# A graph network on one core: another form of the exponential unit in the node stream, and a last edge chunk of two tiles

## The edit

Two things change.

The stream's four exponential units per tick (elu of a matmul's result y plus bias b). Before: ScalarE writes e = exp(y + b), VectorE writes m = min(e, 1) - 1, and VectorE writes max(y + b, m), with y read from PSUM. After: ScalarE writes e = exp(y + b) and r = relu(y + b), both from PSUM, and VectorE writes min(e, 1) + r, both read from SBUF. That is elu plus 1; the 1 is taken out again in the bias of the next layer (`b_up`, which is b less the column sums of the root weights), in the copies that go to tables (bias `minus`, -1) and in the bias of the node network (`bn2s`, with -0.5 in place of +0.5). The layer passes keep their own units as they were.

The 25th chunk. In the edge pass and in each hop, the transposes, matmuls, ScalarE units, scans and row operations of that chunk work on 256 edges in place of 512. The gathers had two tiles for it already, and its transfers to the tables keep their width.

In the graphs that set the order, the durations of these steps are set accordingly (`part` is 0.5 for the 25th chunk, 1 for others).

```diff
@@ -129,6 +130,8 @@
             pe.wait_ge(summed, 1)
             pe.matmul(ps[:, 0, 0:D], w3t[:].rearrange("k t i -> k (t i)"), wlin[:], start=True, stop=True)
             pe.matmul(ps[:, 1, 0:1], bd2[:], ones[:], start=True, stop=True)
+            for l in range(1, LAYERS):
+                pe.matmul(ps[:, 1, l + 3:l + 4], root[:, l, :], ones[:], start=True, stop=True)
             for k in range(2):
                 pe.matmul(ps[:, 1, k + 1:k + 2], wn1[:, 1, k * P:(k + 1) * P], bm3[:], start=True, stop=True)
...
@@ -402,8 +409,8 @@
             add("A_h", k, "act", 0.6, ("A_t", k), ("A_l1", p), ("A_p1", p))
             add("A_l0", k, "pe", 0.9, ("A_h", k))
             add("A_e0", k, "act", 0.7, ("A_l0", k))
-            add("A_m0", k, "dve", 0.43, ("A_e0", k))
-            add("A_h0", k, "dve", 0.75, ("A_m0", k))
+            add("A_r0", k, "act", 0.6, ("A_l0", k))
+            add("A_h0", k, "dve", 0.69, ("A_e0", k), ("A_r0", k))
             if s.source("A", k):
                 add("A_w0", k, "sp", 0.06, ("A_xn", k), seen=2.6)
                 add("A_p1", k, "pe", 0.5, ("A_h0", k), ("B_k3", k), ("A_k2", p))
...
@@ -658,17 +665,17 @@
     narrow = s.ps["C"][:, P:2 * P]
     sigmoid = {"bias": w["half"][:], "scale": 0.5}
     if s.tap:
-        tap("A", 1, "A_p1", s.ps["T"][:])
-        tap("A", 2, "A_p2", s.ps["T"][:])
-        tap("B", 3, "B_p3", s.ps["T"][:])
+        tap("A", 1, "A_p1", s.ps["T"][:], bias=w["minus"][:])
+        tap("A", 2, "A_p2", s.ps["T"][:], bias=w["minus"][:])
+        tap("B", 3, "B_p3", s.ps["T"][:], bias=w["minus"][:])
         tap("C", 4, "C_g1", narrow)
         tap("C", 5, "C_g2", narrow, **sigmoid)
         tap("C", 6, "C_p6", narrow, **sigmoid)
         tap("E", 9, "E_xn", b["E_o"][:], scale=ALPHA)
     step("A_h", b["A_h"][:], ACT.Relu, ("A_t", 0), ("A_l1", 1), ("A_p1", 1))
     for st, l in (("A", 0), ("A", 1), ("B", 2), ("B", 3)):
-        step(f"{st}_e{l}", b[st + "_ex"][:], ACT.Exp, (f"{st}_l{l}", 0),
-             bias=w["b_rel"][:, l:l + 1])
+        step(f"{st}_e{l}", b[st + "_ex"][:], ACT.Exp, (f"{st}_l{l}", 0), bias=w["b_up"][:, l:l + 1])
+        step(f"{st}_r{l}", b[st + "_m"][:], ACT.Relu, (f"{st}_l{l}", 0), bias=w["b_up"][:, l:l + 1])
     step("C_h", b["C_h"][:], ACT.Relu, ("C_t", 0))
     step("C_s1", b["C_s"][:], ACT.Tanh, ("C_g1", 0), n=P, bias=w["iso_b1"][:], scale=0.5)
     step("C_s2", b["C_u"][:], ACT.Tanh, ("C_g2", 0), n=P, bias=w["iso_b2"][:], scale=0.25)
@@ -676,7 +683,7 @@
     step("D_h", b["D_h"][:], ACT.Relu, ("D_t", 0))
     step("D_ra", b["D_n"][:, 0, :], ACT.Relu, ("D_na", 0), ("D_up", 1), bias=w["bn1"][:, 0:1])
     step("D_rb", b["D_n"][:, 1, :], ACT.Relu, ("D_nb", 0), bias=w["bn1"][:, 1:2])
-    step("D_u", b["D_h"][:], ACT.Identity, ("D_up", 0), bias=w["bn2h"][:])
+    step("D_u", b["D_h"][:], ACT.Identity, ("D_up", 0), bias=w["bn2s"][:])
     return steps
 
 
@@ -746,11 +753,9 @@
         steps[what] = step
 
     def elu(stage, l, ex, m, to, *freed):
-        simple(f"{stage}_m{l}", lambda j: dve.tensor_scalar(m[:], ex[:], 1.0, -1.0, ALU.min, ALU.add),
-               (f"{stage}_e{l}", 0))
-        simple(f"{stage}_h{l}",
-               lambda j: dve.scalar_tensor_tensor(out=to[:], in0=s.ps[stage][:], scalar=w["b_rel"][:, l:l + 1], in1=m[:],
-                                                op0=ALU.add, op1=ALU.max), (f"{stage}_m{l}", 0), *freed)
+        simple(f"{stage}_h{l}", lambda j: dve.scalar_tensor_tensor(out=to[:], in0=ex[:], scalar=1.0, in1=m[:],
+                                                                   op0=ALU.min, op1=ALU.add),
+               (f"{stage}_e{l}", 0), (f"{stage}_r{l}", 0), *freed)
 
     norm("A", b["A_x"], None)
     elu("A", 0, b["A_ex"], b["A_m"], b["A_h"])
@@ -786,6 +791,11 @@
 def tiles_in(c):
 
     return [t for t in range(TPC) if (c * TPC + t) * P < E]
+
+
+def filled(c):
+
+    return len(tiles_in(c)) * P
 
 
 def arrived(q, n):
@@ -2078,7 +2088,7 @@
             def turn(what, made, src):
                 def step(q):
                     made(q)
-                    for t in range(TPC):
+                    for t in tiles_in(q):
                         e = slice(t * P, (t + 1) * P)
                         ins = pe.transpose(bank(q)[:, e], src(q)[:, e], w["ident"][:])
                     steps.mark(what, ins)
@@ -2092,15 +2102,17 @@
 
                 def step(q):
                     wait(pe, made, q)
-                    pe.matmul(bank(q)[:], w1, rhs(q), start=True, stop=False)
-                    steps.mark(what, pe.matmul(bank(q)[:], w2, YT[:, span_of(q)], start=False, stop=True))
+                    pe.matmul(bank(q)[:, 0:filled(q)], w1, rhs(q)[:, 0:filled(q)], start=True, stop=False)
+                    steps.mark(what, pe.matmul(bank(q)[:, 0:filled(q)], w2, YT[:, span_of(q, 0, filled(q))], start=False,
+                                               stop=True))
                 return step
 
             def halves(what, made, wt, src, cols):
                 def step(q):
                     wait(pe, made, q)
                     for k in range(2):
-                        ins = pe.matmul(bank(q)[:], wt[:, k, cols], src(q)[:, k, :], start=k == 0, stop=k == 1)
+                        ins = pe.matmul(bank(q)[:, 0:filled(q)], wt[:, k, cols], src(q)[:, k, 0:filled(q)], start=k == 0,
+                                        stop=k == 1)
                     steps.mark(what, ins)
                 return step
 
@@ -2126,7 +2138,7 @@
                     wait(act, made, q)
                     if freed:
                         wait(act, freed[0], q - freed[1])
-                    steps.mark(what, act.activation(to(q), bank(q)[:], func, **kw))
+                    steps.mark(what, act.activation(to(q)[:, 0:filled(q)], bank(q)[:, 0:filled(q)], func, **kw))
                 return run
 
             A = lambda k: lambda q: mA[q % EA][:, k, :]
@@ -2151,7 +2163,8 @@
                 wait(dve, "en", q - 1)
                 if not q:
                     dve.wait_ge(zeroed, 1)
-                steps.mark("run", dve.tensor_tensor_scan(mB[q % EB][:, 0, :], follows[:, span_of(q)], bank(q)[:],
+                steps.mark("run", dve.tensor_tensor_scan(mB[q % EB][:, 0, 0:filled(q)], follows[:, span_of(q, 0, filled(q))],
+                                                         bank(q)[:, 0:filled(q)],
                                                          end[(q - 1) % 2][:], ALU.mult, ALU.add))
 
...
@@ -2167,7 +2180,8 @@
             def add_h(q):
                 wait(dve, "tx", q)
                 dve.wait_ge(r_in[q % ER], 16 * (q // ER + 1))
-                steps.mark("xa", dve.tensor_tensor(hr[q % ER][:], bank(q)[:], hr[q % ER][:], ALU.add))
+                steps.mark("xa", dve.tensor_tensor(hr[q % ER][:, 0:filled(q)], bank(q)[:, 0:filled(q)],
+                                                  hr[q % ER][:, 0:filled(q)], ALU.add))
 
             def add_x(q):
                 wait(dve, "xa", q)
@@ -2288,7 +2302,7 @@
         @block.tensor
         def _(pe):
             def turn(q, src):
-                for t in range(TPC):
+                for t in tiles_in(q % NCH):
                     e = slice(t * P, (t + 1) * P)
                     ins = pe.transpose(bank(q)[:, e], src[:, e], w["ident"][:])
                 return ins
@@ -2315,7 +2329,9 @@
                 wait(dve, "run", q - 1)
                 wait(dve, "tx", q - HA)
                 before = agg[(q - 1) % HA][:, CH - 1:CH]
-                steps.mark("run", dve.tensor_tensor_scan(agg[q % HA][:], follows[:, span_of(q % NCH)], bank(q)[:], before,
+                n = filled(q % NCH)
+                steps.mark("run", dve.tensor_tensor_scan(agg[q % HA][:, 0:n], follows[:, span_of(q % NCH, 0, n)],
+                                                         bank(q)[:, 0:n], before,
                                                          ALU.mult, ALU.add))
 
             def mixed(q):
@@ -2326,7 +2342,7 @@
                     wait(dve, "o", p)
                 elif p >= 0:
                     dve.wait_ge(row_out[p % HR], 16 * (p // HR + 1))
-                for t in range(TPC):
+                for t in tiles_in(c):
                     e, k = slice(t * D, (t + 1) * D), c * TPC + t
                     ins = dve.scalar_tensor_tensor(out=rows[q % HR][:, e], in0=bank(q)[:, e], scalar=g["mix"][:, k:k + 1],
                                                    in1=YT[:, span_of(c, t, D)], op0=ALU.mult, op1=ALU.add)
```

More of the change, by code:

```diff
@@ L62, in load_weights @@
     root, rel = tile("root", [P, LAYERS, D]), tile("rel", [P, LAYERS, D])
-    b_rel = tile("b_rel", [P, LAYERS])
+    b_rel, b_up = tile("b_rel", [P, LAYERS]), tile("b_up", [P, LAYERS])
     w1, wlin = tile("w1", [P, HG]), tile("wlin", [HG, D])
@@ L76, in load_weights @@
     ones, half, ident = tile("ones", [P, 1]), tile("half", [P, 1]), tile("ident", [P, P])
+    minus, bn2s = tile("minus", [P, 1]), tile("bn2s", [P, 1])
     bz = tile("bz", [P, 1])
@@ L142, in _ @@
```

(48 more changed lines are left out.)

## The program it belongs to

```python
def _L0_gnn_ref(...):
    for l in range(4):
        agg = segment_sum(X[src], dst) * inv_deg
        X = elu(agg @ Ws_rel[l] + bs_rel[l] + X @ Ws_root[l])
...
def _L2_gnn_ref(...):      # edge network, then node network
    h = relu(concat(x[row], x[col]) @ Wm1 + bm1)
    h = relu(h @ Wm2 + bm2)
    agg = segment_sum(h @ Wm3 + bm3, col) / clip(count, 1)
    return x + relu(concat(x, agg) @ Wn1 + bn1) @ Wn2 + bn2
...
def _L3_gnn_ref(h, norm, src, dst):
    for _ in range(10):
        h = segment_sum((h * norm)[src], dst) * norm * 0.9 + h0 * 0.1
...
for net in (_L0_gnn_ref, _L1_gnn_ref, _L2_gnn_ref, _L3_gnn_ref):
    x = x + net(maximum(layernorm(x), 0), ...)
```

## Where the time went without the edit

| | before |
|---|---|
| median of 3 runs | 4052.75 us (4045.76 to 4053.01) |
| the profiled execution's own time | 4053.3 us |
| its span | 4051.5 us |
| TensorE busy | 3145.7 us, 78% |
| VectorE busy | 2938.6 us, 73% |
| ScalarE busy | 2540.5 us, 63% |
| GpSimd busy | 2507.0 us, 62% |
| granted TensorE clock, mean | 0.896 |

### Profiler output for the unedited kernel

How to read it: one execution, slowest core, us unless ns; L and a number is a source line. 1 busy time by engine, 2 the same in 40 slices (tenths; PEclk the granted TensorE clock), 3 DMA queues, 4 the chain that set the end, 5 groups by cost and what they waited for, 6 DMA issues and landing times. The chain is left out here.

```text
span 4051.5 us, 53955 instructions
## 1 busy us (share of the span) xinstructions
PE 3145.7 (78%) x14556; PEld 1876.2 (46%) x14556; DVE 2938.6 (73%) x9351; ACT 2540.5 (63%) x5183; POOL 2507.0 (62%) x2398
## 2 busy tenths in 40 slices
PE   4788887668999987788749997777878787878730
PEld 1455554334555564455524443454444454455420
DVE  6777777966776776787764445888888888888850
ACT  1577776698777755677724444577767766667510
POOL 2687652287676685677633313676676667667676
PEclk9899998889999997899879998899999989988865
DMA  2233344334454452223413332333343333334321
GB/s 79 68 112 106 107 121 169 116 102 147 149 160 141 145 178 78 56 60 105 143 61 108 110 97 80 111 115 118 110 125 109 111 117 113 107 112 125 96 78 41
DMA packets 277343, 444.18 MB, mean 110 GB/s; under 512 B 68133, under 2 KB 105175, under 8 KB 276786
## 3 DMA queue, kind: packets, MB, share of 16 engines
q1 hardware_dynamic: 204850, 321.10, 23.4%
q0 software_dynamic: 72192, 119.64, 11.7%
HBM read 222.39 MB, written 219.37 MB: 109 GB/s over the span
## 5 line engine op out<-in xcount | busy, mean ns | idle before, releaser
L2270 POOL DMA_INDIRECT hop_V<-hop_table,g_row x980 | 996.7, 1017 | 435.1 <-issue 291.2
L1509 POOL DMA_INDIRECT layer_V<-table,g_row x294 | 299.0, 1017 | 138.6 <-issue 84.3
L1805 POOL DMA_INDIRECT gcn_V<-table,g_row x294 | 302.9, 1030 | 119.3 <-issue 97.4
L2318 DVE TENSOR_TENSOR_SCAN hop_agg<-g_follows,hop_agg,hop_ps 128x512 f32<-128x512 uint8 x250 | 317.9, 1272 | 46.7 <-PE hop_ps L2293 46.6
L2331 DVE SCALAR_TENSOR_TENSOR hop_rows<-hop_ps,g_mix,YT 128x128 f32<-128x128 f32 x1000 | 278.5, 343 | 80.4 <-PE hop_ps L2293 79.8
L643 ACT ACTIVATE all_A_xn<-all_A_x,all_L_nm,all_L_rs 128x128 f32<-128x128 f32 x492 | 202.0, 482 | 143.4 <-DVE all_L_nm L734 143.4
L2293 PE MATMUL hop_ps<-w_ident,hop_V 128*128 128x128 f32 x1000 | 173.6, 304 | 131.7 <-DMA hop_V<-hop_table,g_row 130.9
L2293 PE MATMUL hop_ps<-w_ident,hop_agg 128*128 128x128 f32 x1000 | 179.2, 310 | 67.5 <-DVE hop_agg L2318 67.1
L643 ACT ACTIVATE all_D_xn<-all_C_out,all_L_nm,all_L_rs 128x128 f32<-128x128 f32 x492 | 201.3, 482 | 23.4 <-DVE all_L_nm L734 23.4
L2293 PEld LDWEIGHTS hop_ps<-w_ident,hop_V 128*128 128x128 f32 x1000 | 126.7, 154 | 188.7 <-DMA hop_V<-hop_table,g_row 172.3
L643 ACT ACTIVATE all_E_o<-all_D_out,all_L_nm,all_L_rs 128x128 f32<-128x128 f32 x492 | 201.8, 487 | 6.1 <-DVE all_L_nm L734 6.1
(11 more groups left out here) (550 smaller groups left out, 9668.9 us busy)
## 6 DMA issues: line engine op xcount, KB each, us to landing
hop_table<-hop_rows SPq DMA_DIRECT2D x225, 256.0 KB
layer_mean<-mean SPq DMA_DIRECT2D x100, 256.0 KB, 3.0
all_A_x<-in_x SPq DMA_DIRECT2D x98, 256.0 KB, 2.9
out<-all_E_o SPq DMA_DIRECT2D x98, 256.0 KB
table<-pre_all_tap SPq DMA_DIRECT2D x75, 256.0 KB
table<-layer_em SPq DMA_DIRECT2D x75, 256.0 KB, 2.4
hop_V<-hop_table,g_row POOLq DMA_INDIRECT x980
hop_table<-pre_all_tap SPq DMA_DIRECT2D x50, 256.0 KB
```

The source lines that it names most:

```text
L1509: pool.indirect_dma_start(V[q % LV][:, t * D:(t + 1) * D], None, T[l], bass.IndirectOffsetOnAxis(index[:, k:k + 1], 0), bounds_check=slots ...
L1805: pool.indirect_dma_start(V[q % GV][:, t * HG:(t + 1) * HG], None, T[4 + p], bass.IndirectOffsetOnAxis(g["row"][:, k:k + 1], 0), bounds_ch ...
L2270: pool.indirect_dma_start(V[q % HV][:, t * D:(t + 1) * D], None, table(p), bass.IndirectOffsetOnAxis(g["row"][:, k:k + 1], 0), bounds_chec ...
L2318: steps.mark("run", dve.tensor_tensor_scan(agg[q % HA][:], follows[:, span_of(q % NCH)], bank(q)[:], before, ALU.mult, ALU.add))
```

## Timing with the edit

The kernel needs nearly the same time, 0.41% more.

| | before | after |
|---|---|---|
| median (6 runs each) | 4051.08 us | 4067.27 us |
| lowest to highest | 4044.64 to 4053.02 us | 4060.88 to 4068.72 us |
| span of the profiled execution | 4051.5 us | 4065.7 us |
| ratio after / before, 95% interval | | 1.0041 (1.0029 to 1.0053) |

The kernel became slower by 16 us. These are the lines of the page of the changed kernel: busy time of each engine, and the groups that answer to the earlier trace rows.

A forecast was written before the change was run, and what follows sets the result against it. GpSimd's gathers were taken to pace the hops, with the 25th chunk alone on TensorE ending the edge pass. Savings of 22 and 9 us, less losses of 12 and 2, made 17 us less: 4036 us, range 4000 to 4075.

The forecast's parts named there:

- GpSimd keeps its pace in the hops: Hops: GpSimd's 980 gathers of 1017 ns set the pace; neither VectorE nor ScalarE is the limit, so no loss.
- 12 us are lost where layer 1 begins: Layer 1's first pass: ScalarE, busy 177 of 200 us, gains 2.7 us a tick over 4 or 5 ticks, losing 12 us.
- the nine waits between hops get 22 us shorter: Between hops: the last chunk's halved transposes, scan and row operations save 2.5 us a hop, nine times, 22 us.
- the edge pass gets 9 us shorter: End of the edge pass: the 25th chunk's shorter matmuls, transposes, ScalarE units and scan save about 9 us.
- the prelude loses 2 us: Stage before layer 1, 32 ticks in 754 us: a tick's serial chain gets no shorter, so 2 us lost.
- The strongest way to the other side: Stage before layer 1 and layer 1: ScalarE becomes pacer, gives back 45 us, about 4080 us; slower had 0.23.

## Review

### Why the prediction was wrong

The prediction was 4036 us, 17 us less than before, range 4000 to 4075, with faster at 0.58; 4067.3 us was measured, 16 us more than before. The time is inside the range and the sign is wrong.

**The main cause.** The new form of the exponential unit ends in a VectorE sum min(e, 1) + r whose two operands both lie in SBUF; the old one read one of its two from PSUM. Such a sum of 685 ns holds up a gather that GpSimd starts while it runs: one that started 0.1 us after a sum took 1.45 us where its neighbours took 1.00 us, and the 91 such gathers of the hops took 1250 ns on average. With the rectifier's result written back into its PSUM bank, everything else of the change as it is, the kernel took 4020.2 us, 0.9942 (0.9921 to 0.9963) of before. Against 1.0041 for the change that is 1.0 per cent, some 41 us. With the sum reading its second operand from PSUM and the rectifier still writing to SBUF, where nobody reads it, the kernel took 4018.5 us, 0.9925 (0.9903 to 0.9948), some 46 us less than the change. The reverse holds too: the kernel before, with nothing but its four operations per tick switched to two SBUF operands, took 4113.3 us, 1.0178 (1.0149 to 1.0208) of before. Without that loss the change is a gain of about 25 us; with it, a loss of 16. TensorE's granted clock does not explain the stages that got longer. With the 25th chunk's change alone the layer passes took 782.0 us at a clock of 0.91, and in the changed kernel 794.0 us at the same 0.91. The second network's passes took 504.1 us before at 0.84, and 516.2 us at 0.85 in the changed kernel with its rectifiers cut to 16 of their 512 columns.

"SBUF — State Buffer" of the Trainium skill, section "Who interferes with whom", says that a VectorE instruction with two SBUF inputs contends with a GpSimd instruction that reads SBUF, and that one with at most one SBUF input, outside the two-port modes, does not. The traces agree: 1112 ns on average for the hops' gathers that overlap such a sum (their row numbers lie in SBUF), 1009 ns with one operand in PSUM. The same section infers that `tensor_tensor`, the plain operation on two inputs, leaves GpSimd's descriptor generation alone; the gathers here were held up by a sum of the same kind. It is their start that waits: the 148 under which the sum began only after they had started took 1027 ns, against 1250 ns for the 91 that started under one. Why the start alone waits, no run shows.

**Step by step**, each as the prediction had it, and what was found. Stage by stage, the prelude came out 15 us longer than forecast, the second network's passes 10, the hops with the output 6 and the layer passes 2; the edge pass came out 2 us shorter.

- That GpSimd keeps its pace in the hops. This is the step that failed. The forecast had read rightly that GpSimd's gathers pace the hops, had counted the sum only as 50 ns less of VectorE's time, and had not asked where its operands lie; the price of holding GpSimd up was nothing in every stage. (It gave the gathers and their issue gaps as 1421 us with the waits of 129 us beside them. They are 1288 us, and the 1421 us hold the waits too; its sum does not use the figure.) The gathers of the hops took 1013.4 us in place of 996.7, where with one operand in PSUM they take 986.8 us. The second network's passes, for which the forecast had no term, lost 10 us by the same cause: 513.7 us in the change, 504.3 us in both kernels with the operand in PSUM, 504.1 us before, and 516.3 us for the kernel before with two SBUF operands. In the layer passes it is shown in part: 794.0 us in the change, 781.4 us with the rectifier written to PSUM, 786.3 us with the rectifier left unread, 779.6 us before; but two SBUF operands in the kernel before cost them only 2.5 us (782.1). By these single profiles, each good to some 5 us, 8 to 13 of the 14 us come back with a PSUM operand, and the two SBUF operands alone do not make them: what in the rest of the change they need was not found.
- That 12 us are lost where layer 1 begins, because ScalarE is busy 177 of 200 us there. Wrong: the stretch from the end of the prelude to the first gather of the first layer's table took 156.3 us against 155.0. That the layer passes as a whole lost 14 us, near the 12, is luck: the loss lies behind that stretch, and with the rectifiers cut to 16 columns, 172 us less of ScalarE's work in the whole kernel, the layer passes got back 4 us, and the kernel took 1.0054 of before, no less than the change. A busy share of 88% over 200 us was no limit here.
- That the nine waits between hops get 22 us shorter by the halved last chunk. The size came out near, 129 us to 102 us, but by luck, not for the reason given. With the chunk's change alone the nine waits were 131.6 us and the kernel took 1.0000 (0.9986 to 1.0013) of before. The halved steps were there (a scan of 0.74 us for 1.27 us), but VectorE's fixed order puts stream work between the last chunk's steps, and the longest wait became 21.5 us. In the changed kernel, which also takes the clip off VectorE, all nine waits lay between 9.5 and 13.1 us. Whether that is VectorE's lighter load or the order that the schedule then finds was not separated.
- That the edge pass gets 9 us shorter. Right: 414.1 to 403.2 us, 10.9 us, and 7.2 us with the chunk's change alone.
- That the prelude loses 2 us. It ended 17 us later, the largest miss of a single stage. Of these, 8 us are won back with the rectifier in PSUM. Moving VectorE's 13.5 us operation back behind the last tick's first units gave 3 us. The rest, against before, is about as large as the 5 us by which the unchanged prelude differs between two profiles, and its cause stays open.
- The strongest way to the other side was put as ScalarE becoming the pacer, at 4080 us. The time did end on that side, but by another mechanism.

So the sum is: 41 to 46 us lost to the two SBUF operands, and 25 to 30 us won by the rest, which leaves 16 lost. Where the gain of the rest lies is read from the profile of the kernel with the rectifier in PSUM against that of before: 11 us in the edge pass, 23 in the waits between hops (129 to 106), 10 in the hops' gathers and 6 at the start of the output, less 9 in the prelude and 2 in the layer passes. These two profiles are 38 us apart, more than the medians, so each term is good to some microseconds only.

The 10 us of the gathers have a cause of the same kind: the clip that the change removes, min(e, 1) - 1 from SBUF to SBUF in 438 ns. In the kernel before, the 208 hop gathers that overlap one took 1061 ns on average, the other 772 took 1005 ns. The kernel's own sum, with one operand in PSUM, is harmless there: the 97 gathers that start while one runs, and overlap no clip, took 1005 ns. The same section of "SBUF — State Buffer" in the Trainium skill counts such one-input operations among those that can run in a two-port mode and then take the interface that GpSimd needs; the traces agree.

### What to carry to other kernels

Where GpSimd issues the transfers that pace a stage, look at the operands of each VectorE operation and not only at its time: here a two-operand elementwise operation on SBUF tiles held up the gathers that GpSimd was about to start, and the same operation with one operand in PSUM did not. If a ScalarE result is only read by VectorE, it can be written back into the PSUM bank that it came from: in this kernel ScalarE's busy time rose by 31 us (2809.8 to 2840.6) and the whole still took some 41 us less. Before pricing a move of work between engines by their busy shares, price it at the engine that paces the stage, though it has no part in the move.

### What the runs showed of the hardware that was not expected

- Two gathers of the changed kernel, which started with 0.58 and 0.53 us of a sum with two SBUF operands still to run, took 0.45 and 0.40 us longer than their neighbours: they lost most of what was left of the sum. A gather that had started before the sum lost next to nothing (148 of them, 1027 ns; 1009 ns for the 741 that met no sum). VectorE's sum was hardly lengthened: 685 ns on average, against 678 and 679 ns in the two kernels with one operand in PSUM.
- The 50 ns that the sum got shorter by (741 to 685 ns) do not go with where its operands lie. With a column of a tile as its scalar the operation took 741 ns, both with an operand in PSUM and with two in SBUF; with the constant 1.0 it took 685 ns with two in SBUF and 678 ns with one in PSUM. The two arithmetic steps changed along with the scalar, and the runs do not part the two.
- It is the held transfer that costs, not the length of the VectorE operation: 492 operations of 741 ns with two SBUF operands in the kernel before (741 ns as with one operand in PSUM) raised GpSimd's busy time by 68 us (2507.0 to 2574.7) and the whole by some 70 us.
- ScalarE wrote its result into the PSUM bank that it read in 659 to 662 ns, against 679 to 694 ns for the same 512 columns into SBUF in the changed kernel.
